# First-layer weight quantization: block maxima grouped, clamp folded into the rounding, 16-bit element powers, scales divided anew

**Profile.** How to read it: one execution, slowest core, us unless ns; L and a number is a source line. 1 busy time by engine, 2 the same in 40 slices (tenths; PEclk the granted TensorE clock), 3 DMA queues, 4 the chain that set the end, 5 groups by cost and what they waited for, 6 DMA issues and landing times.

```text
span 603.9 us, 24300 instructions
## 1 busy us (share of the span) xinstructions
PE 462.8 (77%) x9741; PEld 369.7 (61%) x9741; DVE 458.3 (76%) x2311; ACT 308.4 (51%) x1573; POOL 94.7 (16%) x232
## 2 busy tenths in 40 slices
PE   2000466664587999999999999999999999978762
PEld 2000344443466987886787788688778768866641
DVE  4999999998868768757866875885786687567543
ACT  4149766655445635554554464455456346535423
POOL 3050000000403001500410230050041024002002
PEclk9555556556555555555555555555555555555555
DMA  8404200000000000000000000000000000000000
GB/s 290 163 1 134 76 2 1 2 1 1 1 3 3 3 3 4 3 4 11 4 4 11 4 4 3 12 4 4 12 3 4 11 4 4 3 12 2 4 10 9
DMA packets 8329, 12.58 MB, mean 21 GB/s; under 512 B 764, under 2 KB 6936, under 8 KB 8216
## 3 DMA queue, kind: packets, MB, share of 16 engines
q1 hardware_dynamic: 8072, 10.50, 5.1%
q10 hardware_dynamic: 144, 0.52, 0.4%
HBM read 9.98 MB, written 1.05 MB: 18 GB/s over the span
## 4 chain that ended last, share of the span: by engine, by line
PE 59%; DVE 25%; ACT 10%; issue 4%; DMA 1%; POOL 1%; SPq 1%; ACTq 0%; DVEq 0%; POOLq 0%
PE pk L907 37%; PE psA L810 7%; PE psA L752 7%; DVE hit L1056 6%; DVE hpart L1316 3%; ACT w_d L489 2%; ACT wq L489 2%; DVE sg L1070 2%; PE psB L789 2%; PE psB L867 1%; DVE low L1063 1%; ACT rrow L617 1%; ACT zrow L619 1%; DVE pk L1311 1%; PE psB L778 1%
## 5 line engine op out<-in xcount | busy, mean ns | idle before, releaser
L907 PE MATMUL pk<-hpart,whi 128*128 128x4 f16 (+1 forms) x5120 | 226.9, 167 | 0.0
L907 PE MATMUL pk<-hpart,wlo 128*128 128x4 f16 x3072 | 186.8, 168 | 23.7 <-DVE hpart L1316 18.3
L907 PEld LDWEIGHTS pk<-hpart,wlo 128*128 128x128 f16 x3072 | 142.5, 105 | 91.9 <-DVE hpart L1316 88.9
L907 PEld LDWEIGHTS pk<-hpart,whi 128*128 128x128 f16 x5120 | 195.8, 103 | 0.0
L617 ACT ACTIVATE rrow<-pk 128x8 f32<-128x8 f32 x256 | 46.0, 180 | 138.5 <-PE pk L907 136.8
L1311 DVE TENSOR_TENSOR_SCAN pk<-rrow,pk 128x24 f32<-128x24 f32 x256 | 54.2, 212 | 70.5 <-ACT rrow L617 58.5
L619 ACT ACTIVATE zrow<-pk 128x8 f32<-128x8 f32 x256 | 46.2, 181 | 63.1 <-PE pk L907 63.1
L682 PE MATMUL psA<-onesb,hit 128*128 128x1 bf16 x512 | 33.7, 170 | 58.1 <-DVE hit L1056 54.6
L1316 DVE TENSOR_TENSOR_SCAN hpart<-zrow,pk 128x24 f16<-128x24 f32 x256 | 52.0, 203 | 31.7 <-ACT pk L621 31.1
L810 PE MATMUL psA<-x1buf,wih 128*128 128x128 f32 x192 | 65.0, 450 | 1.1 <-DVE pk L1217 1.0
L682 PEld LDWEIGHTS psA<-onesb,hit 128*128 128x128 bf16 x512 | 23.5, 107 | 64.5 <-issue 51.3
(11 more groups left out here) (227 smaller groups left out, 768.4 us busy)
## 6 DMA issues: line engine op xcount, KB each, us to landing
w_g<-in_L_ffn_w_gate_dram SPq DMA_DIRECT2D x2, 1024.0 KB, 6.1
w_u<-in_L_ffn_w_up_dram SPq DMA_DIRECT2D x2, 1024.0 KB, 7.4
w_d<-in_L_ffn_w_down_dram SPq DMA_DIRECT2D x2, 1024.0 KB, 8.0
xs<-in_x_dram SPq DMA_DIRECT2D x4, 256.0 KB, 6.5
out_dram<-res SPq DMA_DIRECT2D x32, 32.0 KB, 1.6
whh<-in_L_cond_W_hh_dram SPq DMA_DIRECT2D x1, 768.0 KB, 9.7
wih<-in_L_cond_W_ih_dram SPq DMA_DIRECT2D x1, 768.0 KB, 10.9
cond_bc<-in_cond_dram ACTq DMA_DIRECT2D x1, 512.0 KB, 5.2
```

What stands on the lines that cost most here:

```text
L907: mm = nc.tensor.matmul(o, lhsT, rhs, start=False, stop=(last is not None and k == KC - 1), skip_group_check=True)
```

**Timings so far.**

- time before, median of 3 runs: 605.57 us (604.98 to 606.2)
- the profiled execution: its own time, its span: 605.58 us, 603.9 us
- busy PE, DVE, ACT, POOL: 77%, 76%, 51%, 16%
- chain of work that ended last, by engine: PE 59%, DVE 25%, ACT 10%, issue 4%
- TensorE clock granted, 40 to 80 us and 80 to 100 us: 0.50 and 0.52 of full speed

**Computes.**

```python
def _quantize_elem(x, ebits, mfrac, max_norm):
    ax = jnp.abs(x)
    priv = jnp.floor(jnp.log2(jnp.where(ax == 0, 1.0, ax)))
    priv = jnp.maximum(priv, float(-2 ** (ebits - 1) + 2))
    scale = jnp.exp2(priv - mfrac)
    q = jnp.round(x / scale) * scale
    return jnp.clip(q, -max_norm, max_norm)

def _quantize_mx(x, ebits, mfrac, emax_elem, max_norm):      # weights: 2, 1.0, 2.0, 6.0
    xb = x.reshape(shp[:-1] + (shp[-1] // 32, 32))
    amax = jnp.max(jnp.abs(xb), axis=-1, keepdims=True)
    sexp = jnp.floor(jnp.log2(jnp.where(amax == 0, 1.0, amax))) - emax_elem
    scale = jnp.exp2(sexp)
    return (_quantize_elem(xb / scale, ebits, mfrac, max_norm) * scale).reshape(shp)

x = x + ffn0(top_k_mask(softmax(x) * (fside * cond), 2560), w_gate, w_up, w_down)   # layer 0
x = x + ffn1(gru(cond, x, W_ih, W_hh), w1_gate, w1_up, w1_down)                     # layer 1
```

**Patch.** DVE takes the block maximum of weight 0 and its powers, then the maxima of weights 1 and 2 together and their powers in one set of 128 columns; the maximum over W_hh comes behind them instead of ahead. The division of weight 1 is shared: POOL takes the first 1024 columns, DVE the other 1024. The clamp to 1.5 is no operation of its own any more: its lower bound is part of the addition and its upper bound part of the subtraction, both now `scalar_tensor_tensor`. The element powers are taken from the upper 16 bits of each number and kept as bf16. ACT scales 40 blocks of weight 0 ahead of the first copy of counts, and the other 24 one by one behind the first 24 copies, where two of weight 1 stand already.

```diff
--- before.py
+++ after.py
@@ -113,7 +113,8 @@
         mxs = sb("mxs", [P, 3, 64], F32)
         mxr = sb("mxr", [P, 3, 64], F32)
         wn = w0
-        wm = w1
+        we = [t[:, 0:I].bitcast(BF16) for t in w1]
+        wm = [t[:, I:2 * I].bitcast(BF16) for t in w1]
         wq = [sb(f"wq{n}", [P, 2 * I], BF16) for n in range(3)]
         w0gT = sb("w0gT", [P, KC, I], BF16)
         w0uT = sb("w0uT", [P, KC, I], BF16)
@@ -235,7 +236,7 @@
         kl_ok, va_ok, cout_ok, cm_ok, hblk_ok, mrs_ok, ms16_ok = (
             sem(n) for n in ("kl_ok", "va_ok", "cout_ok", "cm_ok", "hblk_ok", "mrs_ok", "ms16_ok"))
         grow_ok, zpad_ok, ncopy_ok = sem("grow_ok"), sem("zpad_ok"), sem("ncopy_ok")
-        wnd_ok = sem("wnd_ok")
+        wnd_ok, wnu_ok = sem("wnd_ok"), sem("wnu_ok")
 
         def wait(eng, s, n):
 
@@ -364,9 +365,10 @@
             nc.gpsimd.tensor_copy(identb[:, :], ident[:, :]).then_inc(const_ok, 1)
 
 
-            for n in range(2):
-                pool.wait_ge(mxp_ok, 4 * (n + 1))
-                nc.gpsimd.tensor_tensor(blocks(wn[n][:, :]), blocks(w0[n][:, :]), over_blocks(mxr[:, n, :]), ALU.mult).then_inc(wn_ok, 1)
+            pool.wait_ge(mxp_ok, 4)
+            nc.gpsimd.tensor_tensor(blocks(wn[0][:, :]), blocks(w0[0][:, :]), over_blocks(mxr[:, 0, :]), ALU.mult).then_inc(wn_ok, 1)
+            pool.wait_ge(mxp_ok, 9)
+            nc.gpsimd.tensor_tensor(blocks(wn[1][:, 0:I]), blocks(w0[1][:, 0:I]), over_blocks(mxr[:, 1, 0:32]), ALU.mult).then_inc(wn_ok, 1)
 
 
             nc.gpsimd.memset(selT[:, :, NBLK, :], 0.0).then_inc(zpad_ok, 1)
@@ -488,10 +490,10 @@
                     at = slice(MXB * m, MXB * m + MXB)
                     nc.scalar.activation(dst[n][:, at], src[n][:, at], ACT.Copy, scale=by[:, n, m:m + 1]).then_inc(done, 1)
 
-            act.wait_ge(mxp_ok, 12)
+            act.wait_ge(mxp_ok, 9)
             block_scale(wn, w0, mxr, 2, wnd_ok, 0, 64)
             act.wait_ge(wr_ok, 1)
-            block_scale(wq, wn, mxs, 0, wq_ok, 0, 64)
+            block_scale(wq, wn, mxs, 0, wq_ok, 0, 40)
 
             def part_copy(n, g):
                 act.wait_ge(part_ps, n + 1)
@@ -506,6 +508,8 @@
                 act.wait_ge(wr_ok, s + 2)
                 for n in range(32):
                     part_copy(32 * s + n, n % 2)
+                    if not s and n < 24:
+                        block_scale(wq, wn, mxs, 0, wq_ok, 40 + n, 41 + n)
                     block_scale(wq, wn, mxs, s + 1, wq_ok, 2 * n, 2 * n + 2)
                 if not s:
                     for n in range(2):
@@ -689,7 +693,7 @@
             masks_of = {hit_ok: hit, gt_ok: gt}
 
             def weight_transpose(n, c, bank):
-                pe.wait_ge(wq_ok, 64 * (n + 1))
+                pe.wait_ge(wq_ok, 128 if n < 2 else 192)
                 if n == 1:
                     pe.wait_ge(w0t_ok, c + 1)
                 if n == 2:
@@ -1015,37 +1019,46 @@
                 v.tensor_scalar(klo[:, b, :], halves[:, 0::2], -32768, None, ALU.bitwise_xor).then_inc(klo_ok, 1)
 
 
+            def block_max(n):
+                dve.wait_ge(w0_in[n], 16)
+                v.tensor_reduce(mxa[:, n, :], blocks(w0[n][:, :]), AX.X, ALU.max, apply_absolute_value=True).then_inc(mxp_ok, 1)
+
+            def block_power(first, last, done):
+                at = slice(first, last)
+                dve.wait_ge(mxp_ok, done)
+                v.tensor_scalar(mxr[:, at, :].bitcast(I32), mxa[:, at, :].bitcast(I32), EXP_BITS, None, ALU.bitwise_and).then_inc(mxp_ok, 1)
+                dve.wait_ge(mxp_ok, done + 1)
+                v.tensor_scalar(mxs[:, at, :], mxr[:, at, :], 2.0 ** -125, None, ALU.max).then_inc(mxp_ok, 1)
+                dve.wait_ge(mxp_ok, done + 2)
+                v.reciprocal(mxr[:, at, :], mxs[:, at, :]).then_inc(mxp_ok, 1)
+
+            block_max(0)
+            block_power(0, 1, 1)
+            block_max(1)
+            block_max(2)
+            block_power(1, 3, 6)
             dve.wait_ge(whh_in, 16)
             v.tensor_reduce(gmax[:, 0:1], whh[:, :, :], AX.XY, ALU.max, apply_absolute_value=True).then_inc(gmax_ok, 1)
             v.tensor_reduce(gmax[:, 1:2], cols[:, 8:16], AX.X, ALU.max, apply_absolute_value=True).then_inc(gmax_ok, 1)
             dve.wait_ge(gmax_ok, 2)
             v.tensor_scalar(gmax[:, 1:2], gmax[:, 1:2], 1.0, None, ALU.max).then_inc(gmax2_ok, 1)
-
-            for n in range(3):
-                dve.wait_ge(w0_in[n], 16)
-                v.tensor_reduce(mxa[:, n, :], blocks(w0[n][:, :]), AX.X, ALU.max, apply_absolute_value=True).then_inc(mxp_ok, 1)
-                dve.wait_ge(mxp_ok, 4 * n + 1)
-                v.tensor_scalar(mxr[:, n, :].bitcast(I32), mxa[:, n, :].bitcast(I32), EXP_BITS, None, ALU.bitwise_and).then_inc(mxp_ok, 1)
-                dve.wait_ge(mxp_ok, 4 * n + 2)
-                v.tensor_scalar(mxs[:, n, :], mxr[:, n, :], 2.0 ** -125, None, ALU.max).then_inc(mxp_ok, 1)
-                dve.wait_ge(mxp_ok, 4 * n + 3)
-                v.reciprocal(mxr[:, n, :], mxs[:, n, :]).then_inc(mxp_ok, 1)
+            dve.wait_ge(mxp_ok, 9)
+            v.tensor_tensor(blocks(wn[1][:, I:2 * I]), blocks(w0[1][:, I:2 * I]), over_blocks(mxr[:, 1, 32:64]), ALU.mult).then_inc(wnu_ok, 1)
             for n in range(3):
 
                 if n < 2:
                     dve.wait_ge(wn_ok, n + 1)
+                    if n:
+                        dve.wait_ge(wnu_ok, 1)
                 else:
                     dve.wait_ge(wnd_ok, 64)
-                v.tensor_scalar(wn[n][:, :], wn[n][:, :], 1.5, -1.5, ALU.min, ALU.max).then_inc(mxc_ok, 1)
-                dve.wait_ge(mxc_ok, 2 * n + 1)
-                v.tensor_scalar(wm[n][:, :].bitcast(I32), wn[n][:, :].bitcast(I32), EXP_BITS, None, ALU.bitwise_and).then_inc(mxc_ok, 1)
-                dve.wait_ge(mxc_ok, 2 * n + 2)
-
-                v.tensor_scalar(wm[n][:, :], wm[n][:, :], 0.25, 1.5 * 2.0 ** 22, ALU.max, ALU.mult).then_inc(we_ok, 1)
+                v.tensor_scalar(we[n].bitcast(I16), wn[n][:, :].bitcast(I16)[:, 1::2], 0x7F80, None, ALU.bitwise_and).then_inc(mxc_ok, 1)
+                dve.wait_ge(mxc_ok, n + 1)
+                v.tensor_scalar(wm[n], we[n], 0.25, 1.5 * 2.0 ** 22, ALU.max, ALU.mult).then_inc(we_ok, 1)
                 dve.wait_ge(we_ok, n + 1)
-                v.tensor_tensor(wn[n][:, :], wn[n][:, :], wm[n][:, :], ALU.add).then_inc(wrnd_ok, 1)
+                v.scalar_tensor_tensor(wn[n][:, :], wn[n][:, :], -1.5, wm[n], ALU.max, ALU.add).then_inc(wrnd_ok, 1)
                 dve.wait_ge(wrnd_ok, n + 1)
-                v.tensor_tensor(wn[n][:, :], wn[n][:, :], wm[n][:, :], ALU.subtract).then_inc(wr_ok, 1)
+                v.scalar_tensor_tensor(wn[n][:, :], wn[n][:, :], 1.5 * 2.0 ** 22 + 1.5, wm[n], ALU.min, ALU.subtract).then_inc(wr_ok, 1)
 
             def search(s, keys):
 
```

**Outcome.** Run time went down by 1.5%.

The kernel after takes 595.99 us (median of 4 runs, 595.73 to 596.59) against 605.28 us (604.56 to 606.2): ratio 0.9847, 95% interval 0.983 to 0.9864. That is 9.3 us less; the time lies inside the predicted range and 1.6 us under its likeliest case.

What follows compares the result with a forecast made beforehand. DVE was taken as the bound up to the search, with ACT slightly later at the first decision. Shorter head, cheaper rounding and ACT's 1.3 us gone summed to 7 to 9 us less, likeliest 597.6 us, range 594.8 to 600.8.

Steps and rivals of the forecast that it cites:

- DVE is the bound up to the search, and ACT ends a little later still, so both must shrink: Up to the search: DVE's compares open it at 63.95 us; the first decision, 66.82, waits for ACT's scales ending at 66.4.
- About 3 us of DVE's waiting for POOL go, 1.15 comes on for the half division: Before rounding: grouped maxima save about 3 us of waiting, half division adds about 1.15, merged powers save 0.3.
- The clamp's 1.2 us vanish into the two sums at no cost: Rounding of each weight: the 1.2 us clamp goes; the sums, about 2.3 us each, cost the same with it inside.
- The forecast's way to be slower: Rounding: strided 16-bit mask and mixed-type sums at half speed, 5.8 us more a weight, about 616 us; chance of slower 0.03.
- The 16-bit maximum saves 0 to 0.6 us a weight: Rounding of each weight: 16-bit maximum saves 0 to 0.6 us; a weight then takes 6.5 to 7.1 instead of 8.26.
- A third scale behind a copy is hidden or costs a microsecond in all: First search: a third ACT scale behind a copy costs 0.21 us where ACT idles 0.32: hidden, or a microsecond in all.
- The rounding of the three weights: DVE before the search: each weight takes 6.5 to 7.1 us instead of 8.26, so the search starts at 56.4 to 58.3.
- the time ahead of it: Work on the weights before rounding: rounding starts near 36.9 us instead of 39.07.
- ACT's lateness: At the first decision: ACT ends its 40 scales at 55.9, ahead of the search, so the 1.3 us it cost go.

Runs made afterwards that it cites:

- the old head: Kernel after with W_hh's maximum first, maxima and powers weight by weight, POOL dividing the whole second weight: 601.84 us, ratio 0.9921.

**Why the prediction was right.**

The measured gain of 9.3 us comes from the two queues ahead of the first decision of the search for the 2560th key, DVE's and ACT's, and both had to be shortened: the change brings DVE's compares forward by 7.75 us and the end of the scales that ACT works ahead of its first copy of counts by 10.6 us, counted from the start of the work on the weights, and the decision by 8.96.

- *DVE is the bound up to the search, and ACT ends a little later still, so both must shrink.* Right, and the heart of the case. With the new rounding alone in the kernel before, DVE opened the search 4.5 us sooner, stood idle for 5.89 us waiting for counts that ACT had not copied, and the time did not move (ratio 1.0, 0.999 to 1.001). With all 64 scales put back ahead of the first copy in the kernel after, the time rose by 3.5 us; with the old rounding put back there, DVE was late again and it rose by 5.7. So the 1.2 us that ACT costs in the trace before is not what its relief is worth: it is only the amount by which ACT was later than DVE.
- *About 3 us of DVE's waiting for POOL go, 1.15 comes on for the half division.* Right: the time from the start of the work on the weights to the first rounding shrank by 2.42 us where 2.2 was forecast. That the wait was for POOL is shown by the run with the maxima grouped alone: its power mask for two weights took 0.23 us where the two masks of before took 1.59 and 1.84, and an operation of the rounding, put beside POOL's other multiplication, took 4.78 instead of 1.23 us. The wait moved and the time fell by 0.6 us only. In the full change nothing of the kind is left, since the maximum over W_hh and the division that DVE itself takes over lie beside POOL's halved one: POOL's half runs from 33.18 to 35.09, and DVE's share, 1.29 us from 34.88, meets only its end. The forecast named only POOL's first multiplication; that the second must be kept off the rounding too stood in none of its steps. The Trainium skill states this wait as an exclusive lock on a port pair of VectorE and GpSimd (SBUF — State Buffer, Who interferes with whom): tensor_scalar can need the pair and a reduction on trn2 never does, and whoever is later waits for the whole instruction. The trace agrees on each point, with the 4.78, with 4.49 us instead of 3.64 for that POOL multiplication, which came behind DVE's clamp, and with reductions of 2.23 to 2.27 us beside a running POOL multiplication.
- *The clamp's 1.2 us vanish into the two sums at no cost.* Right: a sum with the clamp in it took 2.29 us, as the plain sum did. The forecast's way to be slower, the 16-bit mask or these sums at half speed, did not come about.
- *The 16-bit maximum saves 0 to 0.6 us a weight.* Right, at the upper end: it took 0.69 us where the 32-bit one took 1.23, so the saving is 0.54. With it, the rounding of a weight takes 6.52 us, at the short end of the 6.5 to 7.1 forecast. The mask that reads every second 16-bit number gained nothing, 1.21 against 1.23 us. The Trainium skill gives 693 ns for a tensor_scalar of 2048 bf16 columns and 1227 ns in fp32 (VectorE: DVE Perf Modes, The perf-mode tier table), which the trace confirms with 0.69 and 1.23.
- *A third scale behind a copy is hidden or costs a microsecond in all.* Hidden: ACT's wait shrank from 0.32 to 0.16 us, and the first search took 29.18 us against 29.09.

The size was a little short. The sum was 7 to 9 us less, and its likeliest time of 597.6 us is 8.0 under the 605.57 that was known then; measured were 9.3 less, against a kernel before that took 605.28 in that session. The first decision, forecast at 58.0 to 59.9, came at 57.30, ahead of that range, and at 57.86, still just ahead, without the earlier start of 0.56 that the change did not cause. The rounding of the three weights is the term that came out larger: it saved 5.33 us where the forecast's 6.5 to 7.1 a weight give 3.5 to 5.3; the time ahead of it saved 0.2 more than forecast, and ACT's lateness gave 1.21 where 1.3 was forecast.

**What to carry to other kernels.**

Where two queues meet at one instruction, what a cut in one of them brings is bounded by the other: write down for both when they arrive, and take the later one after the change. Here the new rounding and the grouped maxima, each alone in the kernel before, brought 0 and 0.6 us; the rounding, the divided scales and the head, each undone alone in the kernel after, cost 5.7, 3.5 and 4.7; together they bring 9.3. A DVE operation whose time in the profile is several times that of its twin on an equal tile (here 4.78 us against 1.23) can be a wait in disguise: look which POOL instruction ends during it, and do not free it by moving that instruction onto another such operation.

**What the runs showed of the hardware that was not expected.**

TensorE's granted clock differed between kernels behind the searches, at eight matmuls of L810 (L811 to L814 in other kernels) just ahead of the recurrent steps. Timeline of PE, first the kernel after, then the one with the old head:

```profile
150.95 4.06 PE L814 MATMUL psA<-x1buf,wih 128*128 128x128 f32 x16
...
155.76 1.16 PE L814 MATMUL psA<-x1buf,wih 128*128 128x128 f32 x8 [0.75 <-DVE pk L1230]
```

```profile
155.35 4.05 PE L813 MATMUL psA<-x1buf,wih 128*128 128x128 f32 x16
...
160.16 2.08 PE L813 MATMUL psA<-x1buf,wih 128*128 128x128 f32 x8 [0.76 <-DVE pk L1217]
```

Windows of 3 us, the one just ahead of them and the one that holds them (busy time of PE, PEld, DVE, ACT, POOL, then the granted clock), in the same order:

```profile
152.49:155.49 3.00, 2.52 (x11) 2.02 (x10) 3.00 (x8) 1.05 (x2) 0.00 (x0) 0.60 0.00 0
155.49:158.49 3.00, 2.20 (x34) 1.96 (x35) 1.00 (x6) 1.05 (x3) 0.00 (x0) 0.97 0.00 0
```

```profile
156.97:159.97 3.00, 2.43 (x11) 1.94 (x9) 3.00 (x7) 0.97 (x2) 0.00 (x0) 0.50 0.00 0
159.97:162.97 3.00, 2.54 (x13) 2.39 (x14) 0.90 (x6) 0.86 (x2) 0.00 (x0) 0.50 0.00 0
```

0.97 is nearly the upper level, 2.4 GHz, 0.50 the lower, 1.2 GHz; both came after sixteen like matmuls of 4.06 and 4.05 us and an idle time of 0.75 and 0.76 us. In the kernel after the level had risen just ahead of the eight (0.60 on the mean of the window before), in the one with the old head it had not (0.50). In before, after, the new rounding alone and the 64 scales ahead the eight matmuls took 1.16 us, in the other three 2.07 to 2.08. Whether the measured times show these 0.9 us is open. They would cover the 0.8 us that the old head cost beyond its later decision, and the 0.6 us by which the grouped maxima alone brought less than their decision came sooner (1.2); but the kernel with the old rounding has them too and cost only 0.3 beyond its later decision, and all three amounts are within the intervals of the measured times. What decides the level there was not settled; one execution of each kernel was profiled.
